# A graph network block on one core: edge counts moved from scattered tables in memory to one-hot products in SBUF

## The diff under test

The tables, their clearing, the key comparisons, the scatters and the loads go. Setup now also works out a merge path: 180 steps, one for each chunk of at most 125 edges whose targets lie in one block of 125 nodes (170 chunks and 10 block ends), with a bit for each step that says whether the path moves to the next block. A new stage, between setup and the first layernorm, makes for each step a one-hot fp16 matrix of targets (125 x 128) and, for each of five slices of 250 sources, a one-hot fp16 matrix of sources (125 x 250). Their product is added in PSUM at the place of the step's target block; TensorE works out that place in registers from the bits. Every fifth one-hot source block is made on GpSimd, the others on VectorE. Each finished slice is copied to SBUF as 16-bit integers by ScalarE and VectorE. Graph attention multiplies by the counts from SBUF, and its scratch tiles lie in the place of the normalised input; the weights of the experts are loaded earlier in it.

The diff, cut to its core:

```diff
-TABLES = 3
-GR = 10
-KR = 4
-CLEARED = 16 * TABLES * (T + 1)
-SCATTERED = [16 * len(range(i, CH, TABLES)) for i in range(TABLES)]
-CUT = 130
+STEPS = CH + T
+BITS = 20
+WORDS = STEPS // BITS
+SL = 250
+NSL = N // SL
+SLOT = 256
+OR = 20
...
+                dve.wait_ge(s_path, 8)
+
+                dve.tensor_tensor(past[:, :, :], endf[:, :].unsqueeze(2).to_broadcast([CR, 4, T - 1]),
+                                  edge[:, :].unsqueeze(1).to_broadcast([CR, 4, T - 1]), ALU.is_ge).then_inc(s_path, 1)
+                dve.wait_ge(s_path, 9)
+                dve.tensor_reduce(tile_[:, :], past[:, :, :], AX.X, ALU.add).then_inc(s_path, 1)
+                dve.wait_ge(s_path, 10)
...
+                dve.wait_ge(s_sums, 1)
+                dve.tensor_copy(env.srcp[:, :], ps[4][0:P, 0:STEPS]).then_inc(s_path, 1)
+                dve.scalar_tensor_tensor(env.drel[:, :], stepf[:, :], -float(P), ps[5][0:P, 0:STEPS], ALU.mult, ALU.add)\
+                   .then_inc(s_path, 1)
+                dve.tensor_tensor(jrow[:, :], stepf[0:1, :], ps[6][0:1, 0:STEPS], ALU.subtract).then_inc(s_path, 1)
+                dve.memset(move[:, 0:1], 0.0).then_inc(s_path, 1)
+                dve.wait_ge(s_path, 24)
+
+                dve.tensor_tensor(move[:, 1:STEPS], jrow[:, 1:STEPS], jrow[:, 0:STEPS - 1], ALU.subtract).then_inc(s_path, 1)
+                dve.wait_ge(s_path, 25)
+                dve.wait_ge(s_pow, BITS)
+                dve.tensor_tensor(move[:, :], move[:, :], powf[:, :, :].rearrange("o w b -> o (w b)"), ALU.mult).then_inc(s_path, 1)
+                dve.wait_ge(s_path, 26)
+                dve.tensor_reduce(wordf[:, :], move[:, :].rearrange("o (w b) -> o w b", b=BITS), AX.X, ALU.add).then_inc(s_path, 1)
+                dve.wait_ge(s_path, 27)
+                dve.tensor_copy(env.words[:, :], wordf[:, :]).then_inc(s_path, 1)
...
+                pe.wait_ge(s_path, 20)
+                for h in range(2):
+                    pe.matmul(ps[4][0:P, 0:STEPS], rowf[:, 0, h, :], chosen[:, h, :], start=(h == 0), stop=(h == 1))
+                for h in range(2):
+                    pe.matmul(ps[5][0:P, 0:STEPS], dstr[:, h, :], chosen[:, h, :], start=(h == 0), stop=(h == 1))
+                for h in range(2):
+                    last = pe.matmul(ps[6][0:2, 0:STEPS], env.ones[0:CR, 0:2], passed[:, h, :], start=(h == 0), stop=(h == 1))
+                last.then_inc(s_sums, 1)
...
+def count_edges(env):
+
+    env.stage += 1
+    nc = env.nc
+    f = {n: env.sem("count_" + n) for n in ("hot_dst", "hot_src", "hot_pool", "zero", "used", "done", "out_a", "out_d")}
+    with ExitStack() as ctx:
+        sb = lambda n, s, d=F32: env.sb(ctx, n, s, d)
+        hd = sb("hotd", [P, STEPS, 128], F16)
+        hs = sb("hots", [P, OR, SL], F16)
+        nil = sb("nil", [P, 512], F16)
+        big = ctx.enter_context(nc.psum_tensor(f"big_{env.stage}", [128, 16 * SLOT], F32))
+        with nc.Block() as block:
+            def evacuate(eng, p, half):
+                eng.wait_ge(f["done"], p + 1)
+                for j in range(half, T // 2, 2):
+                    to = env.cnt[:, 2 * j:2 * j + 2, sl(p, SL)]
+                    of = big[0:P, 2 * j * SLOT:2 * (j + 1) * SLOT].rearrange("p (j s) -> p j s", s=SLOT)[:, :, 0:SL]
+                    if half:
+                        eng.tensor_copy(to, of).then_inc(f["out_d"], 1)
+                    else:
+                        eng.activation(to, of, ACT.Copy).then_inc(f["out_a"], 1)
+
+            @block.vector
+            def _(dve):
+                dve.memset(nil[:, :], 0.0).then_inc(f["zero"], 1)
+                for p in range(NSL):
+                    for k in range(STEPS):
+                        n = p * STEPS + k
+                        if p == 0:
+                            dve.tensor_scalar(hd[:, k, :], env.day[:, :], env.drel[:, k:k + 1], None, ALU.is_equal)\
+                               .then_inc(f["hot_dst"], 1)
+                        if n >= OR and n % 5 == 0:
+                            dve.wait_ge(f["used"], (n - OR) // 5 + 1)
+                        if n % 5 == 4:
+                            continue
+                        dve.tensor_scalar(hs[:, n % OR, :], env.node[:, sl(p, SL)], env.srcp[:, k:k + 1], None, ALU.is_equal)\
+                           .then_inc(f["hot_src"], 1)
+                        if p and k == OR - 7:
+                            evacuate(dve, p - 1, 1)
+                evacuate(dve, NSL - 1, 1)
+
+            @block.gpsimd
+            def _(g):
+                for n in range(4, NSL * STEPS, 5):
+                    p, k = n // STEPS, n % STEPS
+                    if n >= OR:
+                        g.wait_ge(f["used"], (n - OR) // 5 + 1)
+                    g.tensor_scalar(hs[:, n % OR, :], env.node[:, sl(p, SL)], env.srcp[:, k:k + 1], None, ALU.is_equal)\
+                     .then_inc(f["hot_pool"], 1)
+
+            @block.scalar
+            def _(act):
+                for p in range(NSL):
+                    evacuate(act, p, 0)
+
+            @block.tensor
+            def _(pe):
+                pe.wait_ge(f["zero"], 1)
+                for p in range(NSL):
+                    if p:
+                        pe.wait_ge(f["out_a"], 3 * p)
+                        pe.wait_ge(f["out_d"], 2 * p)
+                    for j in range(T // 2):
+                        pe.matmul(big[:, 2 * j * SLOT:2 * (j + 1) * SLOT], nil[:, 0:128], nil[:, :], start=True, stop=False)
+                    at = 0
+                    for k in range(STEPS):
+                        n = p * STEPS + k
+                        if n % 5 == 0:
+                            pe.wait_ge(f["hot_src"], 4 * (n // 5 + 1))
+                            pe.wait_ge(f["hot_pool"], n // 5 + 1)
+                            if p == 0:
+                                pe.wait_ge(f["hot_dst"], k + 5)
+                        if k % BITS == 0:
+                            word = pe.value_load(env.words[0:1, k // BITS:k // BITS + 1], min_val=0, max_val=(1 << BITS) - 1)
+                        at = pe.snap((at + ((word >> (k % BITS)) & 1) * SLOT) & (15 * SLOT))
+                        last = pe.matmul(big[:, bass.ds(at, SL)], hd[:, k, :], hs[:, n % OR, :], start=False, stop=False)
+                        if n % 5 == 4:
+                            last.then_inc(f["used"], 1)
+                    for j in range(T // 2):
+                        last = pe.matmul(big[:, 2 * j * SLOT:2 * (j + 1) * SLOT], nil[:, 0:128], nil[:, :], start=False, stop=True)
+                    last.then_inc(f["done"], 1)
...
-def first_layernorm(env, cnt, keys, key_rows):
+def first_layernorm(env):
...
-            @block.sync
-            def _(sp):
-                for g in range(KR):
-                    load_keys(env, sp, keys, key_rows, g)
-                clear_counts(env, sp, cnt)
-
...
-                if counts:
-                    clear_counts(env, sp, cnt[2:])
                 if ahead:
                     ahead.start(sp)
-                if counts:
-                    for g in range(KR, CH // GR):
-                        sp.wait_ge(c_num, 2 * GR * (g - KR + 1))
-                        load_keys(env, sp, keys, key_rows, g)
+                if agg is not None:
                     clear_aggregate(env, sp, agg)
-
-            if counts:
-                @block.gpsimd
-                def _(g):
-                    g.wait_ge(env.sem("tables_cleared"), CLEARED)
...
-                    count((6, 6, 6, 6, 6, 0, 0)[t] if t < 7 else GR)
...
                 sp.wait_ge(g["s_out"], 16)
-                sp.dma_start(srow[:, :], bcast(s_dram, P, N)).then_inc(g["s_row"], 16)
-                for i in range(TABLES):
-                    sp.wait_ge(env.sem(f"count_scattered{i}"), SCATTERED[i])
-                for j in range(T):
-                    for i, used in ((1, "num2"), (2, "num"), (0, "at")):
-                        if j >= 2:
-                            sp.wait_ge(g[used], j - 1)
-                        sp.dma_start(ct[:, j % 2, i, :], cnt[i][0:N * N, :].rearrange("(j s) o -> j (s o)", s=N)[sl(j), :])\
-                          .then_inc(slots[j % 2], 16)
-                sp.wait_ge(g["at"], T)
+                sp.dma_start(srow, bcast(s_dram, P, N)).then_inc(g["s_row"], 16)
                 ahead.start(sp)
-
-            @block.gpsimd
-            def _(pool):
-                scatter_counts(env, pool, cnt, CUT, CH)
-                for i in range(TABLES):
-                    pool.wait_ge(env.sem(f"count_scattered{i}"), SCATTERED[i])
-                for j in range(T):
-                    pool.wait_ge(slots[j % 2], 16 * TABLES * (j // 2 + 1))
-                    pool.tensor_tensor(ct[:, j % 2, 0, :], ct[:, j % 2, 0, :], ct[:, j % 2, 1, :], ALU.add).then_inc(g["num2"], 1)
...
-                    u = j % 2
-                    dve.wait_ge(slots[u], 16 * TABLES * (j // 2 + 1))
-                    num = ct[:, u, 0, :]
-                    dve.wait_ge(g["num2"], j + 1)
```

(182 more changed lines are left out.)

39 lines of the change are left out of this document (8 added, 31 removed).

## The program it belongs to

```python
# src, dst: 10000 random pairs in both directions and 1250 self loops, sorted by dst (stable)
def _L0_gnn_ref(features, edges, W, b, a):
    N = 1250
    OUT_DIM = 512
    SLOPE = 0.1
    emb = features @ W + b
    s_node = emb @ a[:OUT_DIM, 0]
    t_node = emb @ a[OUT_DIM:, 0]
    src = edges[:, 0]
    dst = edges[:, 1]
    e = jnp.exp(jax.nn.leaky_relu(s_node[src] + t_node[dst], negative_slope=SLOPE))
    row_sum = jax.ops.segment_sum(e, src, num_segments=N)
    results = jax.ops.segment_sum(e[:, None] * emb[dst], src, num_segments=N)
    return results / row_sum[:, None]

xn = _layernorm(x, axis=-1)
x = x + _L0_gnn_ref(xn, edge_index_t, ...) + _L0_mix_ref(xn[None], ...)[0]
```

## Baseline

| | |
|---|---|
| time, median of three runs | 3257.26 us |
| span of the profiled execution | 3258.0 us |
| TensorE busy | 2541.5 us (78%) |
| VectorE busy | 1904.9 us (58%) |
| ScalarE busy | 1386.8 us (43%) |
| GpSimd busy | 1223.2 us (38%) |
| moved by transfers | 266.91 MB |

### Profiler output for the unedited kernel

How to read it: one execution, slowest core, us unless ns; L and a number is a source line. 1 busy time by engine, 2 the same in 40 slices (tenths; PEclk the granted TensorE clock), 3 DMA queues, 4 the chain that set the end, 5 groups by cost and what they waited for, 6 DMA issues and landing times. The chain is left out here.

```text
span 3258.0 us, 40872 instructions
## 1 busy us (share of the span) xinstructions
PE 2541.5 (78%) x10976; PEld 1589.2 (49%) x10976; DVE 1904.9 (58%) x4640; ACT 1386.8 (43%) x3809; POOL 1223.2 (38%) x880
## 2 busy tenths in 40 slices
PE   1185700424999988999999936999999998987988
PEld 1044300111675435666666624666666665643453
DVE  2137700212334246888888876999999995233373
ACT  1011000001011026888888825888888884000320
POOL 0006788821000005666666603555656552000000
PEclk9997755767788988999999967999999999987997
DMA  4333311223110305555555514444444442001001
GB/s 150 117 117 69 62 1 1 9 103 128 39 61 1 102 19 141 155 156 155 156 156 155 151 32 109 106 97 94 91 93 94 93 93 75 1 6 58 0 1 32
DMA packets 339575, 266.91 MB, mean 82 GB/s; under 512 B 233316, under 2 KB 276155, under 8 KB 339419
## 3 DMA queue, kind: packets, MB, share of 16 engines
q0 software_dynamic: 223040, 136.22, 18.4%
q1 hardware_dynamic: 116459, 129.77, 13.6%
HBM read 229.52 MB, written 77.13 MB: 94 GB/s over the span
## 5 line engine op out<-in xcount | busy, mean ns | idle before, releaser
L1534 PE MATMUL pey<-W2Ev,erT 128*125 128x512 f16 x2040 | 470.2, 380 | 0.0
L1534 PE MATMUL pey<-W2Ek,erT 128*125 128x512 f16 x2040 | 468.0, 379 | 0.0
L377 POOL DMA_INDIRECT counts<-cnum,cidx x170 | 337.4, 1985 | 322.3 <-DMA counts<-shared 227.3
L1313 POOL DMA_INDIRECT hg<-hidden_k,srci x170 | 210.8, 1240 | 476.6 <-issue 473.4
L1534 PEld LDWEIGHTS pey<-W2Ev,erT 128*125 128x125 f16 x2040 | 273.3, 137 | 137.0 <-issue 1.6
L1534 PEld LDWEIGHTS pey<-W2Ek,erT 128*125 128x125 f16 x2040 | 272.5, 136 | 136.4
L1313 POOL DMA_INDIRECT hg<-hidden_v,srci x170 | 207.7, 1222 | 344.8 <-DVE ehs L1342 249.1
L1342 DVE TENSOR_TENSOR ehs<-peh,hg 125x512 f32<-125x512 f32 x340 | 235.0, 691 | 137.2 <-PE peh L1516 125.9
L1456 ACT ACTIVATE esq<-ehs 125x512 f32<-125x512 f32 x340 | 214.4, 630 | 137.3 <-DVE ehs L1342 137.2
L1320 POOL DMA_INDIRECT eqg<-queries,dsti x170 | 206.0, 1212 | 175.0 <-DVE logits L1385 173.7
L1326 POOL DMA_INDIRECT aggregate<-etot,scati x170 | 231.9, 1364 | 69.0 <-issue 49.3
(11 more groups left out here) (356 smaller groups left out, 4534.8 us busy)
## 6 DMA issues: line engine op xcount, KB each, us to landing
ef<-in_edge_attr SPq DMA_DIRECT2D x340, 62.5 KB
counts<-shared SPq DMA_DIRECT2D x30, 610.4 KB
shared<-counts SPq DMA_DIRECT2D x30, 610.4 KB
shared<-edge_keys SPq DMA_DIRECT2D x17, 610.4 KB
edr<-in_dst SPq DMA_DIRECT2D x170, 61.0 KB
mixW_w<-in_L_mix_w_qkv SPq DMA_DIRECT2D x1, 3072.0 KB
mixW_w<-in_L_mix_W_qkv SPq DMA_DIRECT2D x1, 3072.0 KB
aggregate<-shared SPq DMA_DIRECT2D x11, 257.8 KB
```

The costliest lines, as they stand in the source:

```text
L377: g.indirect_dma_start(out=cnt[c % TABLES][:, :], out_offset=bass.IndirectOffsetOnAxis(ap=env.cidx[:, c:c + 1], axis=0), in_=env.cnum[:, c ...
L1313: g.indirect_dma_start(out=hg[:, u, :], out_offset=None, in_=tab[mode][:, :], in_offset=bass.IndirectOffsetOnAxis(ap=env.srci[:, c:c + 1], ...
L1534: last = pe.matmul(py[u % 2][0:P, :], rT[:, u, r, sl(k)], W2[:, w2, k, :], start=(k == 0 and r == w2), stop=(k == KC - 1 and r == 1))
```

## On the chip

The edit cost 2.4% of the run time.

The change makes the kernel slower: 3330.13 us (median of four runs, 3328.32 to 3330.86) against 3254.7 us before, a ratio, taken from runs in the fast state alone, of 1.0239 with a 95% interval of 1.0222 to 1.0256.

What follows compares the result with a forecast made beforehand. The prediction took waiting for the count tables in memory, not arithmetic, as the bound. Removing 446 us and adding 252 us (about 12 setup, 240 counting stage) nets 194 us, so 3063 us, most likely between 2985 and 3160.

Steps and rivals of the forecast that it cites:

- What is removed: Waits and loads for count tables, 410 us, plus key comparisons in linear attention, 36 us: together 446 us saved.
- The wait before linear attention: TensorE's stand while the block issuing the clearing of the tables ends: 102.5 us, expected to go.
- the one before graph attention: TensorE's stand while GpSimd works off its scatters: 176.4 us, expected to go.
- its ten row blocks: Graph attention's blocks, paced by table loads and GpSimd additions: 166.8 us, expected to fall to about 35 us.
- what follows them: The part after graph attention's row blocks, from 791.3 to 914.1 us, expected to stay.
- The counting stage at 240 us: New stage running alone on the path: 198 us of VectorE blocks plus 42 us for zeroing, evacuation and unhidden steps.
- The way to the other side: Register steps or GpSimd held off stretch a product to 0.52 us: stage 468 us, kernel 3291 us; slower, chance 0.06.
- The other reason named for a longer product: In the counting stage, VectorE holds GpSimd off on shared reads, stretching a product to 0.52 us; no separate chance.

## Review

### Why the prediction was wrong, and where it was right

The prediction was 3063 us, a gain of 194 us; the kernel took 3330.13 us against 3254.7 us, a loss of 75 us.

**The main cause: register arithmetic on TensorE's instruction stream paces the new counting stage.** Five register instructions stand between two products, and in the trace each takes about 0.10 us of TensorE's instruction stream, so that weight loads start 0.53 us apart where 20 products without such work between them ran in 2.5 us. With the arithmetic of 20 products gathered in one place, its 80 instructions took 8.4 us and TensorE stood for 5.6 of them, 45 times over; that kernel took 3265.77 us. 900 products at 0.53 us are 479 us of the stage's 561.5; 45 loads of a word of bits (0.57 us more each), a semaphore wait at every fifth product (0.11 us each), zeroing and copies make up the rest. With the place of each product fixed by its number and no register work, which counts some edges under the wrong target, the same 900 products and the same one-hot blocks took 226 us (26.7 to 252.8 us) and the kernel 2992.71 us, 337 us less than with it.

- *What is removed: right, and somewhat too small.* I expected 446 us to go from linear attention, graph attention and the waits before them. The wait before linear attention went (102.5 to 0.9 us), and so did the one before graph attention (176.4 to 1.1 us). Linear attention, which TensorE began at 152.9 us before and at 607.2 us after, fell from 241 to 184 us without the key comparisons (57 us, predicted 36). Graph attention fell from 344 to 191 us without the loads of the tables (153 us, predicted 132): its ten row blocks gave 141 us of that, and what follows them, which I had put at no change, 9 us. That is 486.5 us, and setup became 5.6 us shorter where I had put 12 us more.
- *The counting stage at 240 us: the term that failed.* It measured 561.5 us. I put it at VectorE's pace, with TensorE's register steps at nothing beyond it, from VectorE's compares, 0.22 us each, and 42 us for zeroing, evacuation and unhidden steps. As a price for those parts it was good: without the register work the stage took 226 us, paced by VectorE. But the pace was not VectorE's. It waited 285.7 us for TensorE in the changed kernel, and GpSimd 354.8 us.
- *The way to the other side: named, and given too little weight.* I wrote that five register steps might stretch a product to 0.52 us and the kernel to 3291 us, and that no row priced them, and gave a slower kernel a chance of 0.06. The products came 0.53 us apart, close to that 0.52, and 0.62 us with everything else in the stage spread over them (561.5 / 900); the removed terms, larger than forecast, took back part of it. An unpriced cost that is paid 900 times is a term of the sum; I had counted it as hidden behind VectorE, with no row to show that it would be.
- *The other reason named for a longer product, GpSimd held off by VectorE, did not happen on the path.* With all blocks on VectorE the kernel took 3312.91 us, 17 us less; GpSimd's fifth took load from an engine that was waiting anyway.
- *Not the clock and not the array.* The granted clock was 1.00 in the first slice and 0.50 in the third, while the products stood apart, and both took 112 us. A product whose place comes from a register is not slow either: with the register worked out once in 20 products the kernel took 2992.4 us, and 20 products ran in 2.5 us.

The sum of what was measured closes: 561.6 us added (26.66 to 588.24 us), 486.5 and 5.6 us removed, and a first layernorm of 18.1 us in both, makes 69.5 us, as measured at the end of graph attention.

The Trainium skill, "Advanced Engine Details and Errata", section Sequencer Loop, says that the sequencer pushes engine instructions into a queue, that it executes a control instruction in its own code, and that other engine instructions can be read and queued meanwhile. With the queue this case's trace agrees: products queued before the 80 register instructions ran on during the first 2.9 of their 8.4 us. Of instructions read meanwhile it shows nothing, since the next product needed the register instructions' result and its weight load started only behind the last of them.

### What to carry to other kernels

Count the instructions that an engine's sequencer must run between two pieces of work, not only the work: a TensorE product of 0.125 us could not hide five register steps of 0.10 us here. Work out addresses once for many products or fix them ahead; a place that was already in a register cost nothing more. No run here did this with the right places, and fetching each place from memory would not help as it stands: one load of a word into a register made the gap between two products 0.57 us longer. In a profile like this one, makers that wait for TensorE together with long "issue" idles on its weight loads say that its instruction stream, and neither the array nor its operands, sets the pace, however high its busy share is (344.5 of 561.5 us here, with 385 ns shown for a product that took 125 ns where nothing stood between it and the next).

### What the runs showed of the hardware that was not expected

- VectorE's compare of 250 fp16 columns is slower beside GpSimd: 348 ns in the mean with GpSimd making every fifth block, 283 ns without. In the timelines, four took 1.21 us in the first case and five 1.07 us in the second:

```profile
304.52 1.21 DVE L351 TENSOR_SCALAR hots<-node,srcp 125x250 f16<-125x250 f16 x4 [2.20 <-PE big L391]
```

```profile
304.74 1.07 DVE L349 TENSOR_SCALAR hots<-node,srcp 125x250 f16<-125x250 f16 x5 [1.66 <-PE big L379]
```

  The first line is the changed kernel's, the second that of all blocks on VectorE. So GpSimd's fifth block, itself 1.07 us long, cost more VectorE time than it saved. The Trainium skill, "GPSIMD Engine Reference", section Key points, says that GpSimd shares its SBUF interfaces with VectorE and contends with VectorE instructions that run in a two-port performance mode or read two SBUF inputs. The two durations are what such contention would give; in which mode the compare ran no run shows.
- The wait that the trace puts down to "DVE hots" before some products is not always VectorE's: with places worked out once a word it is 1.5 us, and it comes every 20 products, where the trace has the word's load and its register steps (1.2 of the 1.5 us). A releaser in this view is inferred, and a stop with a fixed period in one engine's own program is better looked for there.
